# Attention block with a fused feed-forward layer on 8 cores: query slabs that take row statistics and values from the key slabs

## Chip, cores and metric

One Trainium2 chip, all eight cores. Cores 2b and 2b+1 share batch row b: core parity p takes every second group of 256 query rows. Each core computes the keys and values of the whole sequence of its batch row for itself; nothing is exchanged. The metric is the device time in microseconds of the slowest core.

## What is computed

x has the shape (4, 8192, 1024). The reference, cut to what matters (`_layernorm` is a plain layer norm without weights):

```python
h = _layernorm(x)
q, k, v = h @ Wq, h @ Wk, h @ Wv
scores = where(causal, q @ k.T / 32, -inf)
out = layer_norm(softmax(scores) @ v + v, gamma, beta)
x = x + _layernorm(out @ Wfc + bfc)
g = _layernorm(x)
x = x + _layernorm(g @ base_W.T + base_b + shared(g) + routed_top2(g))
```

`shared` is one low-rank pair of matrices (rank 16), `routed_top2` six more of them, weighted by a router's two largest gates.

## The kernel before

All numbers of lines are those of the profile's kernel.

The program has two stages with a fence between them (`P.fence`, where every engine waits for every other and for all DMAs).

**Stage one** makes q, k and v and stores them in DRAM. It goes over 24 slabs of 512 rows of x, held transposed (128 partitions, 8 chunks of 512 rows): first 16 key slabs (`xkvC`, the whole sequence in order), then 8 query slabs (`xqC`, the 4096 rows that belong to this core's queries). The query rows are a subset of the key rows, loaded a second time. For one slab the steps are, in the names of the code:

- `p0_dma_xs` (L407) loads x in float32 (2 MB) into one half of `xs32`, issued on SP. `p0_dma_xsbf` loads the same rows once more, cast to bf16, into `xsbf` (a single buffer), issued on POOL.
- `p0_stats_mm` (L427): ScalarE squares the slab into `xsq` (L431); TensorE adds up `xsbf` and `xsq` over the 1024 features by 16 matmuls against a column of ones, into `psX` and `psS0`.
- `p0_rows` (L446): a chain of small operations on one partition, to and fro between VectorE and ScalarE, makes r = 1/sqrt(var+eps) (`r_r`) and mean times r (`r_mrb`) for the 512 rows.
- `p0_xhat` (L478): one matmul spreads r over 128 partitions (`psS1`), VectorE multiplies the slab by it in 8 chunks (`xhat`, two buffers).
- `p0_proj` (L495): 8 output groups of 8 matmuls each for k (or q in a query slab), with a ninth matmul per group that takes off the mean (`r_mrb` against the weights' column sums), a copy of each group by VectorE into `kstg` (L517), and a store on SP; then 8 such groups for v into `vstg` (L555), and a store. A query slab stores its v into `voscr`, because the second stage adds v of the query's own row to the attention's output.

The groups go round the four banks of `psBig`, so a group needs the copy of the one four before it. The order in which the steps are handed to the engines is written out by hand, a slab ahead; every engine takes its own in this order:

```python
for t in range(nsl):
    if t + 1 < nsl:
        p0_dma_xsbf(slabs[t + 1])
        p0_stats_mm(slabs[t + 1])
        p0_rows(slabs[t + 1])
    if t + 2 < nsl:
        p0_dma_xs(slabs[t + 2])
    p0_proj(slabs[t])
    if t + 1 < nsl:
        p0_xhat(slabs[t + 1])
```

So TensorE sees, between the v groups of one slab and the first k (or q) group of the next: the matmul that spreads r for the next slab, and the 16 matmuls of the statistics of the slab after that. I call this stretch the gap between two slabs. `Plan.op` finds the waits from the names of the buffers.

**Stage two** goes over 16 groups of 256 queries. For each it walks the key tiles (512 keys) up to the diagonal, loads them from `kscr` and `vscr` into a ring of four, multiplies the last tile by a 0/1 mask (`maskt`), and works the previous group's output projection and feed-forward part in between (`epi_gen`). `load_qv` (L676) loads the group's q (`qscr`) and own v (`vown` from `voscr`) on POOL. On the host `_layouts` cuts x for each core, and makes the mask.

Of the kernel before, what the change touches and what calls it, by code (L numbers as in the profile page):

```python
# [12 lines left out]
D = 1024  # L13
# [156 lines left out]
def _plan(P, ng, n_slab_a, dump, p0_only=False):  # L170
# [30 lines left out]
    if dump:  # L201
        for nm in ("dbg_ov", "dbg_x1", "dbg_f", "dbg_xov", "dbg_a"):
# [6 lines left out]
                          kind=scrkind).ap()  # L209
    qscr = nc.dram_tensor("qscr", [NG, 128, NCH * GQ], BF16,  # L210
                          kind=scrkind).ap()
    voscr = nc.dram_tensor("voscr", [NG, 128, 2 * D], BF16,
                           kind=scrkind).ap()

    with ExitStack() as st:
        def sb(name, shape, dt):
            return st.enter_context(nc.sbuf_tensor("s_" + name, shape, dt))
# [137 lines left out]
        with ExitStack() as st0:  # L355
            def sb0(name, shape, dt):
                return st0.enter_context(
                    nc.sbuf_tensor("s_" + name, shape, dt))
# [22 lines left out]
            r_r = sb0("r_r", [1, 512], F32)  # L381
            r_mr = sb0("r_mr", [1, 512], F32)
            r_mrb = sb0("r_mrb", [1, 1024], BF16)

            for wten, crow, wkey, ckey in (
                    (wq, cwq, "wq", "cwq"), (wk, cwk, "wk", "cwk"),
# [18 lines left out]
                return nc  # L405

            def p0_dma_xs(sl):  # L407
                srcC, tok_off, kdst, vdst, is_q, kdkeys, vdkeys = sl
                buf = (tok_off // KT) % 2
                xo = buf * NCH * 512  # L410
                src_ = srcC[tok_off // KT]
                P.op("sync", lambda e: e.dma_start(
                    out=xs32[:, xo:xo + NCH * 512], in_=src_),
                    writes=[f"xs{buf}"], inc=f"q_xs{buf}", inc_by=16,
                    dma=True)

            def p0_dma_xsbf(sl):
                srcC, tok_off, kdst, vdst, is_q, kdkeys, vdkeys = sl
                buf = (tok_off // KT) % 2
                src_ = srcC[tok_off // KT]  # L420
                P.op("pool", lambda e: e.dma_start(
                    out=xsbf[:], in_=src_),
                    writes=["xsbf"], inc=f"q_xsbf{buf}", inc_by=16,
                    dma=True)

            def p0_stats_mm(sl):
                srcT, tok_off, kdst, vdst, is_q, kdkeys, vdkeys = sl  # L427
                buf = (tok_off // KT) % 2
                xo = buf * NCH * 512
                xq_ = xsq  # L430
                P.op("act", lambda e: e.activation(  # L431
                    out=xq_[:], in_=xs32[:, xo:xo + NCH * 512],
                    func=AF.Square), reads=[f"xs{buf}"],
                    writes=["xsq"])
                for i in range(NCH):
                    P.op("pe", MM(psX[0:1, 0:512], onescol[:],
                                  xsbf[:, i * 512:(i + 1) * 512],
                                  i == 0, i == NCH - 1),
                         reads=["onescol", "xsbf"], writes=["psX"])
                for i in range(NCH):  # L440
                    P.op("pe", MM(psS[0][0:1, 0:512], onescol[:],
                                  xq_[:, i * 512:(i + 1) * 512],
                                  i == 0, i == NCH - 1),
                         reads=["onescol", "xsq"], writes=["psS0"])

            def p0_rows(sl):  # L446
                srcT, tok_off, kdst, vdst, is_q, kdkeys, vdkeys = sl
                buf = (tok_off // KT) % 2
                rmu = r_mu[0:1, 0:512]
                rvv = r_var[0:1, 0:512]  # L450
                rrr = r_r[0:1, 0:512]
                rmrb = r_mrb[0:1, buf * 512:(buf + 1) * 512]
                P.op("dve", lambda e: e.tensor_scalar_mul(  # L453
                    out=rmu, in0=psX[0:1, 0:512], scalar1=1.0 / D),
                    reads=["psX"], writes=["r_mu"])
                P.op("dve", lambda e: e.tensor_scalar_mul(
                    out=r_e2[0:1, 0:512], in0=psS[0][0:1, 0:512],
                    scalar1=1.0 / D),
                    reads=["psS0"], writes=["r_e2"])
                P.op("act", lambda e: e.activation(  # L460
                    out=r_mu2[0:1, 0:512], in_=rmu, func=AF.Square),
                    reads=["r_mu"], writes=["r_mu2"])
                P.op("dve", lambda e: e.tensor_sub(
                    out=rvv, in0=r_e2[0:1, 0:512], in1=r_mu2[0:1, 0:512]),
                    reads=["r_e2", "r_mu2"], writes=["r_var"])
                P.op("act", lambda e: e.activation(
                    out=rvv, in_=rvv, func=AF.Ln, bias=cst[0:1, 0:1]),
                    reads=["r_var", "cst"], writes=["r_var"])
                P.op("act", lambda e: e.activation(
                    out=rrr, in_=rvv, func=AF.Exp, scale=-0.5),  # L470
                    reads=["r_var"], writes=["r_r"])
                P.op("dve", lambda e: e.tensor_mul(
                    out=r_mr[0:1, 0:512], in0=rmu, in1=rrr),
                    reads=["r_mu", "r_r"], writes=["r_mr"])
                P.op("dve", lambda e: e.tensor_copy(out=rmrb,
                                                    in_=r_mr[0:1, 0:512]),
                     reads=["r_mr"], writes=[f"r_mrb{buf}"])

            def p0_xhat(sl):
                srcT, tok_off, kdst, vdst, is_q, kdkeys, vdkeys = sl  # L480
                buf = (tok_off // KT) % 2
                xo = buf * NCH * 512
                rrr = r_r[0:1, 0:512]
                P.op("pe", MM(psS[1][:, 0:512], onesf[:], rrr, True, True),
                     reads=["onesf", "r_r"], writes=["psS1"])
                for i in range(NCH):
                    P.op("dve", lambda e, i=i: e.tensor_mul(  # L487
                        out=xhat[:, buf * NCH * 512 + i * 512:
                                 buf * NCH * 512 + (i + 1) * 512],
                        in0=xs32[:, xo + i * 512: xo + (i + 1) * 512],  # L490
                        in1=psS[1][:, 0:512]),
                        reads=[f"xs{buf}", "psS1"],
                        writes=[f"xhat{buf}_{i}"])

            def p0_proj(sl):  # L495
                srcT, tok_off, kdst, vdst, is_q, kdkeys, vdkeys = sl
                buf = (tok_off // KT) % 2
                xh = lambda i: xhat[:, buf * NCH * 512 + i * 512:
                                    buf * NCH * 512 + (i + 1) * 512]
                rmrb = r_mrb[0:1, buf * 512:(buf + 1) * 512]  # L500
# [31 lines left out]
                else:  # L532
                    P.op("sync", lambda e, kdst=kdst: e.dma_start(
                        out=kdst, in_=kstg[:]),
                        reads=["kstg"], writes=list(kdkeys),
                        inc="q_kstg", inc_by=16, dma=True)
                for s4 in range(4):
                    for h in range(2):
                        bank = BIGK[(s4 * 2 + h) % 4]
                        bs = ((s4 * 2 + h) % 4) * 512  # L540
                        for i in range(NCH):
# [15 lines left out]
                                     s4 * D + (h + 1) * 512],  # L557
                            in_=psBig[:, bs:bs + 512]),
                            reads=[bank], writes=["vstg"])
                if is_q:  # L560
                    t2 = tok_off // KT
                    for u in range(2):
                        P.op("sync", lambda e, u=u, t2=t2: e.dma_start(
                            out=voscr[2 * t2 + u],
                            in_=vstg[:, u * 2 * D:(u + 1) * 2 * D]),
                            reads=["vstg"], writes=[vdkeys[u]],
                            inc="q_vstg", inc_by=16, dma=True)
                else:
                    P.op("sync", lambda e, vdst=vdst: e.dma_start(
                        out=vdst, in_=vstg[:]),  # L570
                        reads=["vstg"], writes=list(vdkeys),
                        inc="q_vstg", inc_by=16, dma=True)

            slabs = []
            for t in range(n_slab_a):
                slabs.append((dr["xkvC"], t * KT, kscr[t], vscr[t], False,
                              [f"kscr{t}"], [f"vscr{t}"]))
            for s in range(n_slab_b):
                slabs.append((dr["xqC"], s * KT, None, None, True,
                              [f"qscr{2 * s}", f"qscr{2 * s + 1}"],  # L580
                              [f"voscr{2 * s}", f"voscr{2 * s + 1}"]))
            nsl = len(slabs)
            if nsl:
                p0_dma_xs(slabs[0])
# [91 lines left out]
        def load_qv(g):  # L676
            if g >= ng:
# [6 lines left out]
                inc=f"q_qt{gb}", inc_by=16, dma=True)  # L684
            P.op("pool", lambda e, g=g, gb=gb: e.dma_start(
                out=vown[:, gb * 2 * D:(gb + 1) * 2 * D],
                in_=voscr[g]),
                reads=[f"voscr{g}"], writes=[f"vo{gb}"],
                inc=f"q_vo{gb}", inc_by=16, dma=True)

        def load_x0(g):
# [423 lines left out]
def _layouts(inputs, core):  # L1115
# [3 lines left out]
    rows = np.concatenate([  # L1119
        np.arange(GQ) + GQ * (2 * j + p) for j in range(NG)])  # L1120
    xq = np.ascontiguousarray(xb[rows])
    kq = np.arange(KT)[:, None]
    qq = np.arange(GQ)[None, :]
    mask = (kq <= qq + GQ * p).astype(np.float32)
    f32 = lambda a: np.ascontiguousarray(np.asarray(a, dtype=np.float32))
    def chunked(a):
        t = a.shape[0]
# [1 line left out]
            a.T.reshape(NCH, 128, t // KT, KT).transpose(2, 1, 0, 3)  # L1129
            .reshape(t // KT, 128, NCH * KT))  # L1130
    return {
        "xkvC": chunked(xb),
        "xqC": chunked(xq),
        "xq": xq,
        "wq": f32(inputs["L0_attn_Wq"]),
# [38 lines left out]
```

How the kernel before makes its waits and increments, by code:

```python
            def run(eng):  # L144
                for waits, drain, fn, inc, inc_by in self.ops[name]:
                    for s, v in waits:
                        eng.wait_ge(sems[s], v)
                    if drain:
                        eng.drain()
                    inst = fn(eng)
                    if inc is not None:
                        inst.then_inc(sems[inc], inc_by)
```

## Time and profile before

| | us |
|---|---|
| runs shown | 2985.93 and 3123.72, median 3054.83 |
| the profiled execution, its own time | 2986.96 |
| its span on the slowest core (core 2) | 2985.4 |
| spans of the eight cores | 2969.6 to 2985.4 |
| stage one on core 2, first statistics to first key tile load | 118 to 1107.8 |
| stage two on core 2 | 1107.8 to 2985.4 |

The span runs from a core's first instruction to its last; the profiled execution's time lies 1.56 us above it. The rows further down come from core 2 unless their heading names another core. In a row of a timeline, the number of a group (x8) says how many instructions of the same kind are merged into it, and the bracket is the idle time of the engine just before, with what ended it.

### The profile page before, as it was taken

Reading aid. Unit: us, or ns where it says so; the run is one execution under the profiler, and the core shown is the slowest. Engines: PE = TensorE matmul, PEld = TensorE weight load, DVE = VectorE, ACT = ScalarE, POOL = GpSimd, SP = SyncE. Lnnn points to the kernel's source line nnn. Section 1 sums busy time; section 2 is a strip of 40 time slices with the busy share of each in tenths; the row PEclk is TensorE's granted clock in tenths of the full one; section 3 lists DMA queues with packets and bytes.
Section 4 is the critical chain, followed back from the end, with each engine's and each line's share of the span. In section 5 each row is a group of like instructions: output and inputs, shape, how many; then the busy total and the mean of one; then the engine's idle time right before and its main releaser. Section 6 shows DMA issues by size and latency. Waiting matters only on the chain.

```text
span 2985.4 us, 38633 instructions; the slowest of 8 cores (2969.6 to 2985.4 us)
## 1 busy us (share of the span) xinstructions
PE 2439.9 (82%) x13704; PEld 1237.5 (41%) x13957; DVE 1113.5 (37%) x2243; ACT 543.4 (18%) x1058; POOL 65.9 (2%) x110
## 2 busy tenths in 40 slices
PE   0599999999999977756777888888887989888863
PEld 0133333333333325323434545545455555555541
DVE  1244444544445524342433433332223232323333
ACT  0111111111111102111212222222222222222211
POOL 1000000000000000000000000000000000000000
PEclk9799999999999989878878899999899999999986
DMA  9544444443444224011222423525344444553610
GB/s 167 111 119 125 130 134 141 127 131 117 132 129 141 90 93 170 29 60 54 99 85 71 156 99 114 200 82 198 112 158 171 167 171 156 184 198 113 214 55 14
DMA packets 78636, 374.48 MB, mean 125 GB/s; under 512 B 9216, under 2 KB 26112, under 8 KB 45680
## 3 DMA queue, kind: packets, MB, share of 16 engines
q1 hardware_dynamic: 52352, 285.23, 26.2%
q0 software_dynamic: 26096, 86.77, 13.2%
q8 instruction: 115, 1.88, 0.3%
q14 instruction: 73, 0.60, 0.1%
HBM read 341.29 MB, written 67.11 MB: 137 GB/s over the span
## 4 chain that ended last, share of the span: by engine, by line
PE 68%; DVE 17%; issue 4%; ACT 3%; DMA 3%; DVEq 2%; ACTq 1%; POOL 0%; SPq 0%; POOLq 0%
PE psBig L258 38%; PE psS L258 27%; DVE s_xhat L487 4%; DVEq L149 2%; DVE s_sm L704 2%; DVE s_sm L707 2%; DVE s_xovT L733 2%; PE psT L728 2%; DMA s_wv<-wv 1%; DMA s_bbrow<-baseb 1%; DVE s_xov L720 1%; ACT s_sm L713 1%; PE psX L258 1%; DVE s_tscr L720 1%; DVE s_x1buf L790 1%
## 5 line engine op out<-in xcount | busy, mean ns | idle before, releaser
L258 PE MATMUL psS<-s_qtile,s_ktile 128*128 128x256 bf16 x4352 | 601.5, 284 | 149.5 <-ACT s_ptb L1018 89.0
L258 PE MATMUL psBig<-s_vtile,s_ptb 128*128 128x512 bf16 x2026 | 553.4, 394 | 41.7 <-DVE s_ptb L1023 21.0
L258 PEld LDWEIGHTS psS<-s_qtile,s_ktile 128*128 128x128 bf16 x4352 | 405.0, 101 | 235.2 <-issue 176.3
L1018 ACT ACTIVATE s_ptb<-psS,s_cst 128x256 bf16<-128x256 f32 x544 | 258.0, 474 | 642.4 <-PE psS L258 629.7
L258 PE MATMUL psBig<-s_wv,s_xhat 128*128 128x512 bf16 x1512 | 363.5, 380 | 1.3
L258 PEld LDWEIGHTS psBig<-s_vtile,s_ptb 128*128 128x128 bf16 x2176 | 216.3, 101 | 193.5 <-issue 59.0
L258 PE MATMUL psBig<-s_xhat,s_wk 128*128 128x512 bf16 x992 | 249.3, 384 | 18.4 <-DVE s_xhat L487 13.9
L555 DVE CAST s_vstg<-psBig 128x512 bf16<-128x512 f32 x192 | 132.9, 692 | 280.3 <-PE psBig L258 278.8
L258 PEld LDWEIGHTS psBig<-s_wv,s_xhat 128*128 128x128 bf16 x1536 | 134.4, 98 | 179.5 <-issue 43.5
L720 DVE TENSOR_SCALAR s_tscr<-s_astg,s_sm 128x1024 f32<-128x1024 f32 x64 | 52.0, 813 | 410.3 <-ACT s_sm L717 410.3
L517 DVE CAST s_kstg<-psBig 128x512 bf16<-128x512 f32 x192 | 132.9, 692 | 155.1 <-PE psBig L258 146.5
L728 PE MATMUL psT<-s_identb,s_xov 128*128 128x128 bf16 x512 | 49.4, 255 | 147.6 <-DVE s_xov L720 147.6
L258 PEld LDWEIGHTS psX<-s_onescol,s_ptb 128*128 128x128 bf16 x1088 | 109.5, 101 | 138.0 <-issue 16.9
L258 PEld LDWEIGHTS psBig<-s_xhat,s_wk 128*128 128x128 bf16 x1024 | 90.2, 98 | 150.0 <-issue 66.2
L733 DVE COPY s_xovT<-psT 128x128 bf16<-128x128 bf16 x512 | 115.3, 225 | 98.3 <-PE psT L728 62.3
L704 DVE BATCH_NORM_STATS2 s_sm<-s_astg 128x6 f32<-128x512 f32 x64 | 44.5, 695 | 264.3 <-ACT s_astg L950 145.7
L487 DVE TENSOR_TENSOR s_xhat<-s_xs,psS 128x512 bf16<-128x512 f32 x192 | 131.9, 687 | 20.5 <-PE psS L258 3.7
L258 PE MATMUL psS<-s_bwt,s_xovT 128*128 128x512 bf16 x497 | 133.0, 412 | 6.8 <-DVE s_wh_sb L918 5.8
L258 PE MATMUL psBig<-s_xhat,s_wq 128*128 128x512 bf16 x496 | 126.7, 387 | 12.5 <-DVE s_xhat L487 10.3
L460 ACT ACTIVATE s_r_mu<-s_r_mu 1x512 f32<-1x512 f32 x24 | 15.1, 629 | 666.0 <-DVE s_r_mu L453 666.0
L431 ACT ACTIVATE s_xsq<-s_xs 128x4096 bf16<-128x4096 f32 x24 | 86.8, 3617 | 187.0 <-DMA s_xs<-xkvC 119.9
L258 PE MATMUL psS<-s_wfc,s_xovT 128*128 128x512 bf16 x496 | 119.2, 382 | 1.1 <-ACT s_ptb L1018 0.8
(137 smaller groups left out, 1645.5 us busy)
## 6 DMA issues: line engine op xcount, KB each, us to landing
s_ktile<-kscr SPq DMA_DIRECT2D x88, 1024.0 KB, 6.0
s_vtile<-vscr SPq DMA_DIRECT2D x88, 1024.0 KB, 5.5
s_xs<-xkvC SPq DMA_DIRECT2D x16, 2048.0 KB, 12.5
s_xsbf<-xkvC POOLq DMA_DIRECT2D x16, 1024.0 KB, 13.2
kscr<-s_kstg SPq DMA_DIRECT2D x16, 1024.0 KB, 3.8
vscr<-s_vstg SPq DMA_DIRECT2D x16, 1024.0 KB, 4.5
s_xs<-xqC SPq DMA_DIRECT2D x8, 2048.0 KB, 12.0
s_x0g<-xq POOLq DMA_DIRECT2D x16, 1024.0 KB, 7.2
```

Source lines behind the costliest of these rows:

```text
L149: eng.drain()
L258: return lambda t: t.matmul(out=o, lhsT=l, rhs=r, start=start, stop=stop)
L431: P.op("act", lambda e: e.activation(out=xq_[:], in_=xs32[:, xo:xo + NCH * 512], func=AF.Square), reads=[f"xs{buf}"], writes=["xsq"])
L487: P.op("dve", lambda e, i=i: e.tensor_mul(out=xhat[:, buf * NCH * 512 + i * 512: buf * NCH * 512 + (i + 1) * 512], in0=xs32[:, xo + i * 51 ...
L517: P.op("dve", lambda e, o=o: e.tensor_copy(out=kstg[:, o * 512:(o + 1) * 512], in_=psBig[:, (o % 4) * 512:(o % 4 + 1) * 512]), reads=[bank ...
L555: e.tensor_copy(out=vstg[:, s4 * D + h * 512: s4 * D + (h + 1) * 512], in_=psBig[:, bs:bs + 512]),
L704: P.op("dve", lambda e: e.bn_stats(out=sm[:, 0:6], in_=src_ap[:, 0:512]), reads=list(src_keys), writes=["sm_b0"])
L707: P.op("dve", lambda e: e.bn_stats(out=sm[:, 6:12], in_=src_ap[:, 512:1024]), reads=list(src_keys), writes=["sm_b1"])
L720: P.op("dve", lambda e: e.tensor_scalar(out=dst_ap, in0=src_ap, scalar1=sm[:, 12:13], scalar2=sm[:, 15:16], op0=ALU.subtract, op1=ALU.mult ...
L728: P.op("pe", lambda t, i=i: t.transpose(out=psT[:, i * 128:(i + 1) * 128], in_=src[:, i * 128:(i + 1) * 128], identity=identb[:]), reads=l ...
L733: P.op("dve", lambda e, i=i, qb=qb: e.tensor_copy(out=xovT[:, i * GQ + qb * 128: i * GQ + qb * 128 + 128], in_=psT[:, i * 128:(i + 1) * 128]),
L1018: P.op("act", lambda e, psSm=psSm, m=m: e.activation(out=pt_ap(m), in_=psSm[:, 0:256], func=AF.Exp, scale=SCALE, bias=cst[:, 1:2]), reads= ...
```

## The change

The key slabs are taken in another order of rows: in each 512 rows of `xkvC` this core's own 256 query rows come first and the other parity's 256 rows second. Query slab s holds exactly the first halves of key slabs 2s and 2s+1. The slabs are interleaved: key slab 0, key slab 1, query slab 0, key slab 2, key slab 3, query slab 1, and so on, 24 as before. A query slab then

- loads no bf16 copy, has no square and no statistics matmuls, and gets `r_r` and `r_mrb` by two copies from `hold_r` and `hold_m`, which its two key slabs have filled by two more copies each (1 x 256);
- computes no v; the second stage reads `vown` from the first half of the key tile's rows in `vscr`. `voscr` is gone.

The buffers alternate by the place in the new order instead of the slab's number. The mask follows the new order of keys: lower triangle for the first 256 keys of the diagonal tile, all p for the second 256.

```diff
@@ p0_dma_xsbf, p0_stats_mm
+                if is_q:
+                    return
+                buf = idx % 2
@@ p0_rows
+                if is_q:
+                    rmrb_ = r_mrb[0:1, buf * 512:(buf + 1) * 512]
+                    P.op("dve", lambda e: e.tensor_copy(
+                        out=r_r[0:1, 0:512], in_=hold_r[0:1, 0:512]),
+                        reads=["hold_r0", "hold_r1"], writes=["r_r"])
+                    P.op("dve", lambda e, rmrb_=rmrb_: e.tensor_copy(
+                        out=rmrb_, in_=hold_m[0:1, 0:512]),
+                        reads=["hold_m0", "hold_m1"], writes=[f"r_mrb{buf}"])
+                    return
...
+                hp = (tok_off // KT) % 2
+                P.op("dve", lambda e, hp=hp: e.tensor_copy(
+                    out=hold_r[0:1, hp * 256:(hp + 1) * 256],
+                    in_=rrr[0:1, 0:256]),
+                    reads=["r_r"], writes=[f"hold_r{hp}"])
+                P.op("dve", lambda e, hp=hp: e.tensor_copy(
+                    out=hold_m[0:1, hp * 256:(hp + 1) * 256],
+                    in_=r_mr[0:1, 0:256]),
+                    reads=["r_mr"], writes=[f"hold_m{hp}"])
@@ p0_proj, after the k or q groups and their store
+                if is_q:
+                    return
                 for s4 in range(4):
...
-                if is_q:
-                    t2 = tok_off // KT
-                    for u in range(2):
-                        P.op("sync", lambda e, u=u, t2=t2: e.dma_start(
-                            out=voscr[2 * t2 + u],
-                            in_=vstg[:, u * 2 * D:(u + 1) * 2 * D]),
-                            reads=["vstg"], writes=[vdkeys[u]],
-                            inc="q_vstg", inc_by=16, dma=True)
@@ the slabs
+            order = []
+            for s in range(n_slab_b):
+                order += [("kv", 2 * s), ("kv", 2 * s + 1), ("q", s)]
@@ load_qv
-                in_=voscr[g]),
-                reads=[f"voscr{g}"], writes=[f"vo{gb}"],
+                in_=vscr[g][:, 0:2 * D]),
+                reads=[f"vscr{g}"], writes=[f"vo{gb}"],
@@ _layouts
+    xkv = np.ascontiguousarray(
+        xb.reshape(NG, 2, GQ, D)[:, [p, 1 - p]].reshape(SEQ, D))
+    mask = np.concatenate([
+        (i256[:, None] <= i256[None, :]).astype(np.float32),
+        np.full((GQ, GQ), float(p), dtype=np.float32)], axis=0)
-        "xkvC": chunked(xb),
+        "xkvC": chunked(xkv),
```

TensorE, the gap between the first and the second key slab, before (`s_onescol` is the column of ones, `s_onesf` the row that spreads r, `s_cwv` and `s_cwk` the column sums of the weights):

```order
L258 MATMUL psBig<-s_wv,s_xhat 128x512 x8
L258 MATMUL psBig<-s_cwv,s_r_mrb 128x512
L258 MATMUL psS<-s_r_r,s_onesf 128x512
L258 MATMUL psX<-s_xsbf,s_onescol 1x512 x8
L258 MATMUL psS<-s_xsq,s_onescol 1x512 x8
L258 MATMUL psBig<-s_xhat,s_wk 128x512 x8
L258 MATMUL psBig<-s_r_mrb,s_cwk 128x512
```

The same place in the changed kernel:

```order
L255 MATMUL psBig<-s_wv,s_xhat 128x512 x8
L255 MATMUL psBig<-s_cwv,s_r_mrb 128x512
L255 MATMUL psS<-s_r_r,s_onesf 128x512
L255 MATMUL psBig<-s_xhat,s_wk 128x512 x8
L255 MATMUL psBig<-s_r_mrb,s_cwk 128x512
```

The statistics that stood here are those of the slab after the second key slab; that is a query slab now and has none. The same holds for the gap ahead of every second key slab (8 of them) and ahead of the last slab. Ahead of every query slab but the last, and of the first key slab of each later pair, the 16 matmuls stand as before.

VectorE, the first query slab before (`s_xhat` its scaled input, `s_kstg` and `s_vstg` the copies of its q and v; the five rows of the chain between belong to the slab after it):

```order
L487 TENSOR_TENSOR s_xhat<-s_xs,psS 128x512 x8
L453 TENSOR_SCALAR s_r_mu<-psX 1x512
L456 TENSOR_SCALAR s_r_e<-psS 1x512
L463 TENSOR_TENSOR s_r_var<-s_r_e,s_r_mu 1x512
L472 TENSOR_TENSOR s_r_mr<-s_r_mu,s_r_r 1x512
L475 CAST s_r_mrb<-s_r_mr 1x512
L517 CAST s_kstg<-psBig 128x512 x8
L555 CAST s_vstg<-psBig 128x512 x8
```

The first query slab in the changed kernel:

```order
L508 TENSOR_TENSOR s_xhat<-s_xs,psS 128x512 x8
L465 TENSOR_SCALAR s_r_mu<-psX 1x512
L468 TENSOR_SCALAR s_r_e<-psS 1x512
L475 TENSOR_TENSOR s_r_var<-s_r_e,s_r_mu 1x512
L484 TENSOR_TENSOR s_r_mr<-s_r_mu,s_r_r 1x512
L487 CAST s_r_mrb<-s_r_mr 1x512
L491 COPY s_hold_r<-s_r_r 1x256
L495 CAST s_hold_m<-s_r_mr 1x256
L538 CAST s_kstg<-psBig 128x512 x8
L508 TENSOR_TENSOR s_xhat<-s_xs,psS 128x512 x8
```

The 8 copies of v are gone, and the two copies into the hold rows stand at the end of the chain, ahead of the first copy of the slab's q.

SP, the queue that issues the loads of x and the stores, around two query slabs before:

```order
L569 DMA vscr<-s_vstg 128x4096
L412 DMA s_xs<-xqC 128x4096
L524 DMA qscr<-s_kstg 1024x1x256 x2
L563 DMA voscr<-s_vstg 128x2048 x2
L412 DMA s_xs<-xqC 128x4096
```

And around the first query slab in the changed kernel:

```order
L583 DMA vscr<-s_vstg 128x4096
L411 DMA s_xs<-xkvC 128x4096
L545 DMA qscr<-s_kstg 1024x1x256 x2
L411 DMA s_xs<-xqC 128x4096
L554 DMA kscr<-s_kstg 128x4096
```

The load of x that is issued at the start of a query slab is that of the second key slab after it, and only the query slab's q groups now lie between its issue and the place of its statistics on TensorE.

## Rows read from the trace of the kernel before

**Rows 1.** Page, the chain that ended last, by engine and by line.

```profile
PE 68%; DVE 17%; issue 4%; ACT 3%; DMA 3%; DVEq 2%; ACTq 1%; POOL 0%; SPq 0%; POOLq 0%
```

**Rows 2.** Windows of TensorE, the two stages (busy, instructions, granted clock, DMA share, GB/s).

```profile
118.00:1107.80 989.80, 944.74 (x3809) 0.99 0.42 123
1107.80:2985.40 1877.60, 1471.14 (x9819) 0.89 0.36 126
```

**Rows 3.** Timeline of SP's issues, last query slabs (start us, us, line, what).

```profile
1002.16 1.25 SPq L524 DMA_DIRECT2D qscr<-s_kstg  x2
1019.36 0.80 SPq L563 DMA_DIRECT2D voscr<-s_vstg  x2
1042.40 1.25 SPq L524 DMA_DIRECT2D qscr<-s_kstg  x2
1059.60 0.80 SPq L563 DMA_DIRECT2D voscr<-s_vstg  x2
1085.96 1.79 SPq L524 DMA_DIRECT2D qscr<-s_kstg  x2
1103.16 0.80 SPq L563 DMA_DIRECT2D voscr<-s_vstg  x2
```

**Rows 4.** Timeline of the gap ahead of the second key slab.

```profile
168.94 1.02 PE L258 MATMUL psS<-s_r_r,s_onesf 1*128 1x512 f32 x2
...
170.10 6.14 DVE L487 TENSOR_TENSOR s_xhat<-s_xs,psS 128x512 bf16<-128x512 f32 x8 [0.17 <-PE psS L258]
...
171.61 1.89 PE L258 MATMUL psS<-s_xsq,s_onescol 128*1 128x512 bf16 x8
...
176.33 0.33 SPq L412 DMA_DIRECT2D s_xs<-xkvC  x1
...
176.39 0.38 PE L258 MATMUL psBig<-s_xhat,s_wk 128*128 128x512 bf16 x1 [0.40 <-DVE s_xhat L487]
```

**Rows 5.** Windows of TensorE: a gap with statistics, the last gap without, and behind it.

```profile
1018.50:1026.00 7.50, 6.39 (x25) 1.00 0.36 142
1058.50:1066.00 7.50, 3.79 (x9) 0.77 0.35 141
1066.00:1070.00 4.00, 3.80 (x10) 0.50 0.00 0
1070.00:1075.00 5.00, 5.00 (x17) 0.72 0.00 0
1075.00:1081.00 6.00, 5.84 (x26) 1.00 0.00 0
```

**Rows 6.** Timeline of the last gap and the first groups behind it.

```profile
1062.09 0.38 PE L258 MATMUL psBig<-s_xhat,s_wq 128*128 128x512 bf16 x1 [0.40 <-DVE s_xhat L487]
1062.38 3.81 DVE L487 TENSOR_TENSOR s_xhat<-s_xs,psS 128x512 bf16<-128x512 f32 x5 [0.44 <-issue]
...
1067.39 3.59 PE L258 MATMUL psBig<-s_xhat,s_wq 128*128 128x512 bf16 x8
...
1071.45 2.54 PE L258 MATMUL psBig<-s_xhat,s_wq 128*128 128x512 bf16 x8
```

**Rows 7.** Timeline of SP's issues on core 0, the last two query slabs.

```profile
1034.22 1.25 SPq L524 DMA_DIRECT2D qscr<-s_kstg  x2
...
1076.37 1.25 SPq L524 DMA_DIRECT2D qscr<-s_kstg  x2
```

**Rows 8.** Timeline behind the gap of rows 4: end of VectorE's chain, fifth group.

```profile
181.08 0.41 DVE L475 CAST s_r_mrb<-s_r_mr 1x512 bf16<-1x512 f32 x1
...
181.59 3.04 DVE L517 CAST s_kstg<-psBig 128x512 bf16<-128x512 f32 x4
...
183.46 0.82 PE L258 MATMUL psBig<-s_xhat,s_wk 128*128 128x512 bf16 x3
```

**Rows 9.** The loads of x: ScalarE's square after the load of rows 4, all landings.

```profile
188.90 3.62 ACT L431 ACTIVATE s_xsq<-s_xs 128x4096 bf16<-128x4096 f32 x1 [8.73 <-DMA s_xs<-xkvC]
...
DMA to landing us min/median/max: 10.9/12.3/18.6
```

More of the change, by code:

```diff
@@ L211, in _plan @@
                           kind=scrkind).ap()
-    voscr = nc.dram_tensor("voscr", [NG, 128, 2 * D], BF16,
-                           kind=scrkind).ap()
     with ExitStack() as st:
@@ L383, in _plan @@
             r_mrb = sb0("r_mrb", [1, 1024], BF16)
+            hold_r = sb0("hold_r", [1, 512], F32)
+            hold_m = sb0("hold_m", [1, 512], BF16)
             for wten, crow, wkey, ckey in (
@@ L407, in p0_dma_xs @@
             def p0_dma_xs(sl):
-                srcC, tok_off, kdst, vdst, is_q, kdkeys, vdkeys = sl
-                buf = (tok_off // KT) % 2
+                srcC, tok_off, kdst, vdst, is_q, kdkeys, vdkeys, idx = sl
+                buf = idx % 2
                 xo = buf * NCH * 512
@@ L417, in p0_dma_xsbf @@
             def p0_dma_xsbf(sl):
-                srcC, tok_off, kdst, vdst, is_q, kdkeys, vdkeys = sl
-                buf = (tok_off // KT) % 2
+                srcC, tok_off, kdst, vdst, is_q, kdkeys, vdkeys, idx = sl
+                if is_q:
+                    return
+                buf = idx % 2
                 src_ = srcC[tok_off // KT]
@@ L426, in p0_stats_mm @@
             def p0_stats_mm(sl):
-                srcT, tok_off, kdst, vdst, is_q, kdkeys, vdkeys = sl
-                buf = (tok_off // KT) % 2
+                srcT, tok_off, kdst, vdst, is_q, kdkeys, vdkeys, idx = sl
+                if is_q:
+                    return
+                buf = idx % 2
                 xo = buf * NCH * 512
@@ L446, in p0_rows @@
             def p0_rows(sl):
-                srcT, tok_off, kdst, vdst, is_q, kdkeys, vdkeys = sl
-                buf = (tok_off // KT) % 2
+                srcT, tok_off, kdst, vdst, is_q, kdkeys, vdkeys, idx = sl
+                buf = idx % 2
+                if is_q:
[7 more added lines that the diff above has]
+                    return
                 rmu = r_mu[0:1, 0:512]
@@ L477, in p0_rows @@
                      reads=["r_mr"], writes=[f"r_mrb{buf}"])
+                hp = (tok_off // KT) % 2
[7 more added lines that the diff above has]
+                    reads=["r_mr"], writes=[f"hold_m{hp}"])
             def p0_xhat(sl):
-                srcT, tok_off, kdst, vdst, is_q, kdkeys, vdkeys = sl
-                buf = (tok_off // KT) % 2
+                srcT, tok_off, kdst, vdst, is_q, kdkeys, vdkeys, idx = sl
+                buf = idx % 2
                 xo = buf * NCH * 512
@@ L495, in p0_proj @@
             def p0_proj(sl):
-                srcT, tok_off, kdst, vdst, is_q, kdkeys, vdkeys = sl
-                buf = (tok_off // KT) % 2
+                srcT, tok_off, kdst, vdst, is_q, kdkeys, vdkeys, idx = sl
+                buf = idx % 2
                 xh = lambda i: xhat[:, buf * NCH * 512 + i * 512:
@@ L536, in p0_proj @@
                         inc="q_kstg", inc_by=16, dma=True)
+                if is_q:
+                    return
                 for s4 in range(4):
@@ L559, in p0_proj @@
                             reads=[bank], writes=["vstg"])
-                if is_q:
-                    t2 = tok_off // KT
-                    for u in range(2):
-                        P.op("sync", lambda e, u=u, t2=t2: e.dma_start(
-                            out=voscr[2 * t2 + u],
-                            in_=vstg[:, u * 2 * D:(u + 1) * 2 * D]),
-                            reads=["vstg"], writes=[vdkeys[u]],
-                            inc="q_vstg", inc_by=16, dma=True)
-                else:
[L569 to L581, printed above, removed]
+                P.op("sync", lambda e, vdst=vdst: e.dma_start(
+                    out=vdst, in_=vstg[:]),
+                    reads=["vstg"], writes=list(vdkeys),
+                    inc="q_vstg", inc_by=16, dma=True)
+            order = []
+            for s in range(n_slab_b):
+                order += [("kv", 2 * s), ("kv", 2 * s + 1), ("q", s)]
+            for t in range(2 * n_slab_b, n_slab_a):
+                order.append(("kv", t))
+            slabs = []
+            for idx, (kind, t) in enumerate(order):
+                if kind == "kv":
+                    slabs.append((dr["xkvC"], t * KT, kscr[t], vscr[t],
+                                  False, [f"kscr{t}"], [f"vscr{t}"], idx))
+                else:
+                    slabs.append((dr["xqC"], t * KT, None, None, True,
+                                  [f"qscr{2 * t}", f"qscr{2 * t + 1}"],
+                                  [], idx))
             nsl = len(slabs)
@@ L1121, in _layouts @@
     xq = np.ascontiguousarray(xb[rows])
-    kq = np.arange(KT)[:, None]
-    qq = np.arange(GQ)[None, :]
-    mask = (kq <= qq + GQ * p).astype(np.float32)
+    xkv = np.ascontiguousarray(
+        xb.reshape(NG, 2, GQ, D)[:, [p, 1 - p]].reshape(SEQ, D))
+    i256 = np.arange(GQ)
+    mask = np.concatenate([
+        (i256[:, None] <= i256[None, :]).astype(np.float32),
+        np.full((GQ, GQ), float(p), dtype=np.float32)], axis=0)
     f32 = lambda a: np.ascontiguousarray(np.asarray(a, dtype=np.float32))
```

## Prediction

> **What bounds the kernel now.** I read the chain of waits first, then the two stages as windows, then SP's issues as a clock for the slabs, and last the timeline of one gap between slabs. The chain lies on TensorE for 68% of the span [rows 1]. The windows divide that: in stage one TensorE is busy 944.74 of 989.80 us at a granted clock of 0.99, with the DMA engines at 0.42; in stage two it is busy for less of the time (1471.14 of 1877.60) at 0.89 [rows 2]. The change takes instructions out of stage one alone, and there TensorE itself is the bound, so matmuls that leave it should shorten the stage, where they stand on its path.
>
> SP stores q when the q groups of a slab are done, and v when the v groups are. From store to store the reader finds the rhythm: 1002.16 to 1042.40 is 40.24 us for a slab, 1002.16 to 1019.36 is 17.20 us for its 8 v groups [rows 3], 2.15 us a group. The rest, 40.24 - 2 x 17.20 = 5.84 us, is what the gap adds. In the gap [rows 4] the matmul that spreads r starts at 168.94; VectorE can scale only after it, and its 8 chunks run from 170.10 for 6.14 us. TensorE fills the time with the statistics, then does the first k group as fast as VectorE delivers: its eighth matmul starts at 176.39 and had waited for VectorE. So VectorE sets the length of the gap, and the statistics stand in its shadow.
>
> **The change part by part.** The sum is made against the profiled execution, 2986.96 us. The two runs shown have their median at 3054.83; the lower one, 2985.93, is the one that the profiled execution agrees with.
>
> *The v groups of the query slabs.* They go 8 times, 17.20 us each; all three v parts in rows 3 show the same number, and each lies on TensorE without a wait. 8 x 17.20 = 137.6 us off the path. VectorE's copies behind them were in TensorE's shadow, and so were voscr's stores. Behind a query slab the next gap begins at once, with the last q group's copy where the last v group's was.
>
> *The statistics matmuls of the query slabs.* 8 x 16 matmuls go, but by rows 4 the gap does not get shorter for it: TensorE would only wait longer for VectorE's chunks. I count 0 for the work itself, and then a price, because the stretch gets thin. The trace holds this very case once: the last gap, ahead of slab 23, has no statistics, since no slab follows. In a gap with them TensorE is busy 6.39 of 7.50 us at a clock of 1.00; in that last gap 3.79 of 7.50 us, and the clock falls: 0.77 on average in the gap, 0.50 (1.2 GHz, the lower level) in the four us behind it, full again only by 1075 [rows 5]. The first whole group behind it takes 1071.45 - 1067.39 = 4.06 us instead of 2.15 [rows 6]. The store comes 1085.96 - 1042.40 = 43.56 us after the one before, 3.32 us more than the rhythm [rows 3]. On core 0 the same two stores stand 1076.37 - 1034.22 = 42.15 apart, 1.91 more [rows 7]. The gap ahead of the second key slab of each pair becomes like this: 8 new ones (the one ahead of the last slab has it already). Core 2's case includes a pause of VectorE of 0.44 us that the change need not bring [rows 6], so I take 2.0 us, near the lower row: 8 x 2.0 = 16 us back. The ends I keep are 0 and 3.32 a gap, 0 and 26.6 us in all.
>
> The Trainium skill (TensorE: Matmul & The Clock Gate, section "HAM oscillation — how this bites in real kernels") puts a fall of the clock down to one long idle gap of TensorE, such as a wait for a transfer. No idle piece of the last gap is long (0.40 before a matmul in rows 6), so by that rule the price would be 0 and the sum 2849.4. The trace differs, with 0.50 in rows 5; the same page's "A second HAM failure mode: psum-queue depth-cycling", which lets many short pauses do the same, agrees with it.
>
> *The copies into and out of the hold rows.* A key slab adds two at the end of VectorE's chain, ahead of the copy that frees the first bank. The chain's last cast starts at 181.08 and the k copies at 181.59, 0.51 us a step [rows 8], and each k copy takes 3.04 / 4 = 0.76. Two steps of 0.51 at most (the new ones are half as long) put the first copy's end at 181.59 + 1.02 + 0.76 = 183.37; the fifth group, which needs that bank, started at 183.46. I count 0. Should a step take 0.77, the group would be 0.42 late, in 16 slabs 6.7 us. The two copies of a query slab replace a longer chain: 0.
>
> *The loads.* A query slab is now 40.24 - 17.20 = 23.04 us long, and the load of x issued at its start must be there, squared, when its statistics are due. Counted from the spreading matmul at 168.94, the load is issued at 7.39 [rows 4]; its square starts at 188.90, 12.57 later, and takes 3.62 [rows 9]: ready at 23.58. Due: 23.04 + (171.61 - 168.94) = 25.71. It is in time by 2.13 us. With the longest landing of all, 18.6 [rows 9], it is 3.9 late, of which the 1.1 us that TensorE idles in a gap anyway [rows 5] hide some: 2.8 us at 7 places, 20 us. I count 0, because the median of 12.3 is the nearer row and the transfers per time do not rise (8 of 24 bf16 loads and all voscr stores go).
>
> *The second stage* keeps its instructions; q and own v are loaded in the same sizes from DRAM. 0.
>
> Sum: 2986.96 - 137.6 + 16 = 2865.4; forecast 2865 us, 0.959 of before.
>
> **The rivals.**
>
> *No price in the thin gaps.* If the clock holds in a gap without statistics, the time is 2986.96 - 137.6 = 2849.4. For it: no idle piece there is above about a microsecond. Against: cores 2 and 0 both show the price in the one such gap there is.
>
> *Everything dear.* 3.32 a gap, late copies and late loads: 2849.4 + 26.6 + 6.7 + 20 = 2903. For it: core 2, the slowest, had 3.32; the slack of copies (0.1) and loads (2.13) is small. Against: the median landing.
>
> *Transfers set the pace.* If the loads that used to hide under 40 us cannot be had in 23, a query slab stays as long as before; then 7 of 8 savings go: 2986.96 - 17.2 + 16 = 2986, no change. It takes landings of some 30 us. Against: 18.6 at most, DMA engines at 0.42.
>
> *The clock stays down.* If it does not come back within three groups, as in rows 5, but stays at 0.50 through the key slab, each of its 16 groups costs 4.06 - 2.15 = 1.91 more, 30.6 a slab, and 8 slabs 244: 2849.4 + 244 = 3094, slower. It turns from gain to loss at 17.20 / 1.91 = 9 groups. For it: matmuls ran densely at 0.50 for 4 us in rows 5. Against: the clock was full by 1075 there.
>
> **How the numbers follow.** Forecast (2858 to 2876) 0.62, no price 0.12, everything dear or a part of it (2877 to 2908) 0.17, transfers 0.05, clock stays down 0.04. Faster by over 2% (about what a measurement can tell from no change; below 2927) are the first three, 0.91; within 2% 0.05; slower 0.04. The range goes from 2849.4 less some 6 us for the difference between executions (the cores alone lie 2969.6 to 2985.4) to 2903 and the same 5 more: 2843 to 2908.
>
> **What would show it.** Right: v stores gone from query slabs and two q stores 23 us behind the v store ahead of them; stage one about 868 us instead of 990; ahead of each second key slab a clock under 0.8 and a slab of 42 to 43.6 us; other gaps at 1.00; stage two within 10 us of 1877.60. Wrong: a key slab's thin gap at a clock of 1.00; TensorE waiting for the square behind a query slab for more than a microsecond; a stage two that differs by more than 15 us, which none of my terms holds.

## The result and the profile after

The changed kernel is faster: 0.960 of the kernel before, with a 95% interval of 0.9588 to 0.9613. Its executions lie at 2862.89 to 2871.07 us and those of before at 2981 to 2987, leaving out those in which the cores of a die ran at a lower clock, as cores 4 to 7 did in the profiled execution of the changed kernel, so that its rows are read from cores 0 to 3. The forecast was 2865 us, 0.959.

The two stages as windows, changed kernel, core 2 (busy, instructions, granted clock, DMA share, GB/s), to be held against [rows 2]:

```profile
118.00:980.10 862.10, 807.73 (x3106) 0.94 0.41 121
980.10:2847.40 1867.30, 1458.31 (x9819) 0.90 0.37 127
```

Stage one went from 989.80 to 862.10 us; stage two differs by 10 us, which is no more than its cores differ among themselves (1868.6 to 1877.5 us on cores 0 to 3 before, 1867.3 to 1880.9 after). The mean clock of stage one fell from 0.99 to 0.94. TensorE does less, and does it a little slower: both are in the forecast.

SP's issues, changed kernel, core 2, the first two key slabs behind the start, the first query slab and the key slab behind it, and the end of the stage; to be held against [rows 3]:

```profile
164.81 0.33 SPq L583 DMA_DIRECT2D vscr<-s_vstg  x1
171.13 0.33 SPq L411 DMA_DIRECT2D s_xs<-xkvC  x1
190.04 0.32 SPq L554 DMA_DIRECT2D kscr<-s_kstg  x1
207.24 0.32 SPq L583 DMA_DIRECT2D vscr<-s_vstg  x1
213.56 0.33 SPq L411 DMA_DIRECT2D s_xs<-xkvC  x1
230.28 1.31 SPq L545 DMA_DIRECT2D qscr<-s_kstg  x2
...
270.88 0.33 SPq L583 DMA_DIRECT2D vscr<-s_vstg  x1
...
948.13 0.32 SPq L583 DMA_DIRECT2D vscr<-s_vstg  x1
974.18 1.24 SPq L545 DMA_DIRECT2D qscr<-s_kstg  x2
```

From store to store: the second key slab 207.24 - 164.81 = 42.43 us, the query slab 230.28 - 207.24 = 23.04, the key slab behind it 270.88 - 230.28 = 40.60, the last query slab 974.18 - 948.13 = 26.05. The 40.60 hold a pause of VectorE (0.45 us, the bracket of its row at 233.07 below). The 17.20 us of the v groups are gone in full from the query slab, and the second key slabs pay, as does the last query slab, which paid before too.

The clock there, changed kernel, core 2: the gap ahead of the second key slab (165.5 to 173), what follows, and two gaps with statistics (206 and 231); to be held against [rows 5]:

```profile
165.50:173.00 7.50, 5.32 (x10) 0.51 0.53 176
173.00:176.00 3.00, 3.00 (x8) 0.51 0.90 366
176.00:180.00 4.00, 4.00 (x18) 1.00 0.43 184
206.00:214.70 8.70, 7.58 (x31) 1.00 0.78 183
231.00:239.00 8.00, 6.74 (x28) 1.00 0.94 203
```

The lower level (0.51) holds through the thin gap, the one without statistics, and for one group behind it; in these two gaps with statistics the clock is 1.00. The same stretch as a timeline, against [rows 4, 6]:

```profile
164.90 6.15 DVE L508 TENSOR_TENSOR s_xhat<-s_xs,psS 128x512 bf16<-128x512 f32 x8 [0.17 <-PE psS L255]
165.73 0.59 PE L255 MATMUL psBig<-s_xhat,s_wk 128*128 128x512 bf16 x1 [0.98 <-DVE s_xhat L508]
...
171.19 0.59 PE L255 MATMUL psBig<-s_xhat,s_wk 128*128 128x512 bf16 x1 [0.19 <-DVE s_xhat L508]
...
172.25 3.59 PE L255 MATMUL psBig<-s_xhat,s_wk 128*128 128x512 bf16 x8
```

VectorE's 8 multiplications take 6.15 us as before. The slow matmuls between them cost little, because each waits for VectorE anyway; the price is the whole group at 172.25, which takes 3.59 us instead of 1.90, and what stands next to it. No idle piece of TensorE in this gap is longer than 0.98 us; in the last gap of before the longest was 0.99, not the 0.40 that the prediction names.

The copies and the load that I had costed at nothing, changed kernel, core 2, the query slab's start and the gap behind it (a row's bracket is the idle time before it):

```profile
218.81 0.28 DVE L491 COPY s_hold_r<-s_r_r 1x256 f32<-1x256 f32 x1
219.18 0.28 DVE L495 CAST s_hold_m<-s_r_mr 1x256 bf16<-1x256 f32 x1
...
226.47 3.62 ACT L434 ACTIVATE s_xsq<-s_xs 128x4096 bf16<-128x4096 f32 x1 [9.07 <-DMA s_xs<-xkvC]
...
231.88 1.89 PE L255 MATMUL psS<-s_xsq,s_onescol 128*1 128x512 bf16 x8
...
233.07 3.81 DVE L508 TENSOR_TENSOR s_xhat<-s_xs,psS 128x512 bf16<-128x512 f32 x5 [0.45 <-issue]
```

A hold copy is 0.28 us, a step of 0.37. The load issued at 213.56 is squared at 226.47 + 3.62 = 230.09, and its sums start at 231.88 without a wait: in time by 1.8 us.

Statistics in the gap do not always keep the clock. Changed kernel, core 1, the same gap as the last one above:

```profile
237.19 3.81 DVE L508 TENSOR_TENSOR s_xhat<-s_xs,psS 128x512 bf16<-128x512 f32 x5 [0.44 <-issue]
...
241.77 3.48 PE L255 MATMUL psBig<-s_xhat,s_wk 128*128 128x512 bf16 x8
```

VectorE pauses there as on core 2, and the first whole group behind the gap takes 3.48 us, the slab 42.23. On core 2 the clock stayed at 1.00 in spite of the pause. What decides it is not shown.

### The profile page after: what moved, and what is told of

Read it like the earlier page. It is cut to its first block, busy times and chain, and to the rows that moved or that the text cites. A ratio compares the mean times of both kernels' runs of the same rounds, so it can differ in the third digit from the quotient of the medians.

```text
span 3026.8 us, 37023 instructions; the slowest of 8 cores (2847.4 to 3026.8 us)
## 1 busy us (share of the span) xinstructions
PE 2514.1 (83%) x13253; PEld 1218.9 (40%) x13253; DVE 1058.6 (35%) x2187; ACT 498.7 (16%) x1026; POOL 61.5 (2%) x102
## 4 chain that ended last, share of the span: by engine, by line
PE 68%; DVE 17%; issue 4%; DMA 3%; ACT 3%; DVEq 2%; ACTq 1%; POOL 0%; SPq 0%; POOLq 0%
PE psBig L255 38%; PE psS L255 27%; DVE s_xhat L508 4%; DVEq L149 2%; DVE s_sm L724 2%; DVE s_xovT L753 2%; DVE s_sm L727 2%; PE psT L748 2%; DMA s_wv<-wv 1%; DMA s_bbrow<-baseb 1%; DVE s_xov L740 1%; ACT s_sm L733 1%; DVE s_tscr L740 1%; DVE s_x1buf L810 1%; DVE s_x1buf L985 1%
## 5 line engine op out<-in xcount | busy, mean ns | idle before, releaser
L255 PE MATMUL psS<-s_qtile,s_ktile 128*128 128x256 bf16 x4352 | 619.1, 291 | 148.5 <-ACT s_ptb L1038 85.3
L255 PE MATMUL psBig<-s_vtile,s_ptb 128*128 128x512 bf16 x2176 | 611.3, 408 | 31.0 <-DVE s_ptb L1043 19.3
L255 PE MATMUL psBig<-s_xhat,s_wk 128*128 128x512 bf16 x1024 | 319.7, 455 | 22.8 <-DVE s_xhat L508 22.8
L255 PE MATMUL psBig<-s_wv,s_xhat 128*128 128x512 bf16 x1024 | 288.2, 433 | 0.0
L578 DVE CAST s_vstg<-psBig 128x512 bf16<-128x512 f32 x128 | 88.6, 692 | 237.6 <-PE psBig L255 237.6
L255 PEld LDWEIGHTS psBig<-s_wv,s_xhat 128*128 128x128 bf16 x1024 | 97.7, 106 | 151.0 <-issue 145.4
L255 PE MATMUL psBig<-s_xhat,s_wq 128*128 128x512 bf16 x512 | 149.3, 439 | 3.8 <-DVE s_xhat L508 3.8
L255 PE MATMUL psS<-s_wfc,s_xovT 128*128 128x512 bf16 x512 | 131.5, 403 | 0.8 <-ACT s_ptb L1038 0.8
L434 ACT ACTIVATE s_xsq<-s_xs 128x4096 bf16<-128x4096 f32 x16 | 57.9, 3617 | 426.8 <-DMA s_xs<-xkvC 426.7
L733 ACT ACTIVATE s_sm<-s_sm,s_cst 128x1 f32<-128x1 f32 x128 | 37.7, 295 | 446.7 <-DVE s_sm L730 444.0
```

The costliest lines, as they stand in the source:

```text
L255: return lambda t: t.matmul(out=o, lhsT=l, rhs=r, start=start, stop=stop)
L578: e.tensor_copy(out=vstg[:, s4 * D + h * 512: s4 * D + (h + 1) * 512], in_=psBig[:, bs:bs + 512]),
L733: P.op("act", lambda e: e.activation(out=sm[:, 14:15], in_=sm[:, 13:14], func=AF.Ln, bias=cst[:, 0:1]), reads=["sm_mv", "cst"], writes=["s ...
```

## The experiments

Ratios are against the kernel before, run on the same chip. My theory: the whole gain is the v groups; the statistics matmuls left out save nothing, since VectorE sets the length of the gap, and their absence lets the clock fall. The rivals: leaving out the statistics has a worth of its own; or the longer second key slabs have another cause, such as the copies or a late load.

**Filling the thin gaps.** The sums of the added matmuls are never read.

```diff
+            def p0_fill():
+                for i in range(NCH):
+                    P.op("pe", MM(psX[0:1, 0:512], onescol[:],
+                                  wk[:, i * 512:(i + 1) * 512],
...
+                for i in range(NCH):
+                    P.op("pe", MM(psS[0][0:1, 0:512], onescol[:],
+                                  wv[:, i * 512:(i + 1) * 512],
...
@@ p0_stats_mm
                 if is_q:
+                    p0_fill()
                     return
@@ the loop: ahead of the last slab, too
+                    else:
+                        p0_fill()
```

> The changed kernel, with 16 matmuls of the weights against the column of ones, their sums never read, put into the 9 gaps that have no statistics (ahead of each second key slab and of the last slab). If the thin gap's price is the clock's: a granted clock of 1.00 through these gaps, second key slabs at 40.24 us instead of 42.1 to 42.9, the last query part at 23.04 instead of 26.04, in all 8 x 2.15 + 3.0 = 20 us less than the changed kernel's 2865.5, about 2845.5 us. If the price comes from something else in these gaps (the copies of the hold rows, a late load): no change, 2865. If the extra matmuls do not stand in VectorE's shadow: 9 x 3.5 = 31 us more, less the 20, about 2877.

Measured: 2840.75 and 2846.98 us, ratio 0.9527 (0.9493 to 0.9561). The gap of the second key slab and what follows it, core 5 of this kernel:

```profile
167.50:175.00 7.50, 6.54 (x28) 1.00 0.34 141
175.00:179.00 4.00, 4.00 (x19) 1.00 0.76 266
```

The clock stays at 1.00, all second key slabs take 40.24 us (40.60 where VectorE pauses), the last query part 23.05. 144 matmuls more, nothing else changed, and the kernel is (0.9600 - 0.9527) x 2986 = 22 us faster. That rules out the copies and the load as the cause, which are still there, and shows that the matmuls stand in VectorE's shadow.

**The v groups back, statistics still left out.**

```diff
@@ p0_proj
-                if is_q:
-                    return
                 for s4 in range(4):
...
+                if is_q:
...
+                        P.op("sync", lambda e, u=u, t2=t2: e.dma_start(
+                            out=voscr[2 * t2 + u],
...
+                    return
```

> The changed kernel, with the query slabs computing and storing their v as before, so that only the statistics are left out. If the v groups carry the whole gain, 8 x 17.2 = 137.6 us come back: 2865.5 + 137.6 = 3003 us, which is slower than the kernel before (2987) by the price of the thin gaps. If the statistics left out had a worth of their own (8 x 3.5 us of matmuls): 2987 - 28 = 2959 us or less.

Measured: 2999.99 to 3002.67 us, ratio 1.0058 (1.0033 to 1.0082). SP's issues of its core 7, from the first query slab to the second key slab of the next pair:

```profile
232.64 1.29 SPq L547 DMA_DIRECT2D qscr<-s_kstg  x2
249.84 0.80 SPq L586 DMA_DIRECT2D voscr<-s_vstg  x2
...
290.08 0.32 SPq L592 DMA_DIRECT2D vscr<-s_vstg  x1
...
332.36 0.32 SPq L592 DMA_DIRECT2D vscr<-s_vstg  x1
```

17.20 us for v as in [rows 3], 40.24 for the first key slab, 42.28 for the second. So one half of the change, alone, makes the kernel slower by 0.6%, little but clear of the interval, although it takes away 128 matmuls, 8 squares and 8 loads. The rival with a worth of their own (2959 us or less) is out.

**The statistics back, v left out.** The query slabs load the bf16 copy, square and sum as before; the hold rows are gone.

```diff
@@ p0_dma_xsbf, p0_stats_mm
-                if is_q:
-                    return
@@ p0_rows
-                if is_q:
...
-                    return
...
-                    out=hold_r[0:1, hp * 256:(hp + 1) * 256],
...
-                    out=hold_m[0:1, hp * 256:(hp + 1) * 256],
```

> The changed kernel, with the query slabs computing their own statistics as before (square, bf16 load, 16 matmuls, chain), no hold rows; v stays left out. If the statistics stand in VectorE's shadow and their matmuls keep the clock up: 2865.5 - 8 x 2.15 = 2848 us, second key slabs at 40.24 us; the last gap stays as it is. If leaving them out is worth what their matmuls take: 2865.5 + 28 = 2893 us. If the additional loads are late in the short query slabs: waits for the square ahead of key slabs, some us each, up to 2880.

Measured: 2847.14 to 2852.63 us, ratio 0.9548 (0.9526 to 0.9569). Key slabs take 40.24 us, query slabs 23.04; around one VectorE pause three slabs are up to 1.6 us longer, and the last query slab, whose gap is still thin, takes 24.6 to 26.1. The 8 additional squares and loads show nowhere. The other half of the change is thus worth more alone than both halves together.

**The multiplications moved into the slab before.** If VectorE sets the gap, the way out is to let it work ahead; `xhat` has two buffers and `r_r` is ready early in the slab before.

```diff
@@ p0_proj, behind the copy of k or q group o
+                    if nxt is not None:
+                        if is_q and o == 3 or not is_q and o == NCH - 1:
+                            p0_xhat(nxt, "spread")
+                        elif is_q and o > 3:
+                            p0_xhat(nxt, (2 * (o - 4), 2 * (o - 4) + 1))
@@ p0_proj, behind the copy of a v group
+                        if nxt is not None:
+                            p0_xhat(nxt, (s4 * 2 + h,))
@@ the loop
-                    p0_proj(slabs[t])
-                    if t + 1 < nsl:
-                        p0_xhat(slabs[t + 1])
+                    p0_proj(slabs[t],
+                            slabs[t + 1] if t + 1 < nsl else None)
```

> The changed kernel, with the matmul that spreads r and VectorE's 8 multiplications for the next slab moved into the slab before it (one after each v group; in a query slab two after each of the last four q groups). If VectorE's multiplications set the length of the gap: a gap with statistics shrinks from 5.84 to about 4.4 us (spread 0.94 and statistics 3.5), 15 of them, 21 us; a gap without from some 8 to 0.9 us with the clock at 1.00, 9 of them, 65 us; 2865.5 - 86 = 2780 us. If something else sets it (the bank's copies, the loads): 2846 us or more.

Measured: 2815.56 to 2840.85 us, ratio 0.9471 (0.94 to 0.9541). Better, but by (0.9600 - 0.9471) x 2986 = 39 us: more than half of the expected 86 is missing. (The expectation counts 15 gaps with statistics; there are 14, a difference of 1 us.) Second key slabs take 35.58 us and the last query slab 17.51, as expected; the key slabs behind a query slab take 37.9 behind the seventh of them and 40.3 to 45.9 elsewhere. Core 3 of this kernel, the timeline behind the first query slab:

```profile
228.33 1.52 SPq L554 DMA_DIRECT2D qscr<-s_kstg  x2
...
229.20 0.53 POOL L422 DMA_DIRECT2D s_xsbf<-xkvC  x1 [21.08 <-PE psX L255]
...
230.01 1.16 SPq L411 DMA_DIRECT2D s_xs<-xqC  x1
...
243.15 3.04 DVE L542 CAST s_kstg<-psBig 128x512 bf16<-128x512 f32 x4 [7.36 <-DMA qscr<-s_kstg]
243.99 3.57 PE L255 MATMUL psBig<-s_xhat,s_wk 128*128 128x512 bf16 x8 [5.00 <-DVE s_kstg L542]
```

A new wait has come up. With the gap closed the copies of k are due 7.5 us after the store of q out of the same buffer was issued (243.15 - 7.36 - 228.33), and that store, with two loads issued within 2 us behind it, needs until 243.15. In the changed kernel (core 2) the stores out of this buffer land in 3.6 to 5.5 us, here in up to 14.1. VectorE waits 7.36 us, TensorE 5.00 for its bank, and the clock is down to the lower level behind it. Behind the seventh query slab, whose key slab takes 37.9, there is no bf16 load, since no key slab is left to be loaded:

```profile
840.76 1.23 SPq L554 DMA_DIRECT2D qscr<-s_kstg  x2
...
842.33 1.07 SPq L411 DMA_DIRECT2D s_xs<-xqC  x1
...
848.25 2.26 DVE L542 CAST s_kstg<-psBig 128x512 bf16<-128x512 f32 x3
```

The two halves of this store land after 3.5 and 5.3 us, with the float32 load behind them all the same, and the copies of k do not wait.

**q staged in v's buffer,** which is free in a query slab:

```diff
+                stg = vstg if is_q else kstg
+                skey = "vstg" if is_q else "kstg"
                     P.op("dve", lambda e, o=o, stg=stg: e.tensor_copy(
-                        out=kstg[:, o * 512:(o + 1) * 512],
+                        out=stg[:, o * 512:(o + 1) * 512],
```

> The kernel with the early multiplications (e4_early), with q staged in v's buffer instead of k's. In e4_early the first copy of k behind a query slab waited for the store of q out of the same buffer, and the slabs there took 41 to 45 us where the last of them took 37.9. If that buffer is the cause: all these slabs at 37.9 us, some 35 to 45 us less than e4_early, about 2778 us. If the late load of x behind the query slab is the cause: TensorE waits for the square instead, and the slabs stay at 41 us or more, about 2805 us or more.

Measured: 2780.71 and 2792.93 us. SP's issues of its core 2 have q stored out of the other buffer, and the slab lengths read from such rows are 35.57, 22.17 and 38.24 us, over and over, on all cores (the longest key slab is 39.80). The stores of q are as slow as they were in k's buffer, up to 15.5 us on core 2, but no copy of k waits for them. Sharing the buffer was the cause of the wait, not a late load of x. Run again for an interval:

> e5_early_vstg again, unchanged, for an interval: two executions of it lie at 2780.71 and 2792.93 against 2986 before, so a ratio between 0.930 and 0.937 is expected. A ratio above 0.9395 would say that it is no better than e6_early_vstg_stats.

Measured: 2776.70 to 2786.39 us, ratio 0.9318 (0.930 to 0.9337). Stage one on core 5, from the same start as above:

```profile
118.00:898.00 780.00, 766.23 (x3173) 0.99 0.45 134
```

TensorE is busy for 766 of 780 us, at a clock of 0.99. This version beats both kernels. It lies (0.9600 - 0.9318) x 2986 = 84 us below the changed kernel, where 86 had been expected of the early multiplications.

**The same with the query slabs' own statistics.**

> The same with the query slabs computing their own statistics (as in e3_stats_back). With VectorE's multiplications no longer in the gap, nothing hides the 16 matmuls: the second key slabs take 35.6 + 3.4 = 39.0 us instead of 35.6, 8 x 3.4 = 27 us more than e5_early_vstg, about 2805 us; leaving out the statistics, a loss of 17 us in the changed kernel, would here be a gain of 27. If something else still hides them or the clock still asks for them: the same as e5_early_vstg or less. If the 8 additional bf16 loads are late: more than 2820 us.

Measured: 2802.78 to 2808.93 us, ratio 0.9395 (0.9381 to 0.9409). SP's issues of its core 2, a second key slab from store to store:

```profile
168.65 0.33 SPq L574 DMA_DIRECT2D vscr<-s_vstg  x1
...
207.45 0.32 SPq L574 DMA_DIRECT2D vscr<-s_vstg  x1
```

38.80 us against 35.58 without them: 3.22 a slab, 26 us over 8, as expected. Going by the ratios (their intervals allow some 7 us either way), leaving out the statistics costs (0.9600 - 0.9548) x 2986 = 16 us where VectorE sets the gap, and brings (0.9395 - 0.9318) x 2986 = 23 us where it does not.

## Why the prediction was right

- *v groups, 137.6 us off:* on core 2 the query slabs are 22.97 to 23.04 us long, 40.24 - 17.20; the last one, with its thin gap, takes 26.05. The two halves run apart bear it out: with v back the kernel is 137 us slower than the changed one, 3002.4 against 2865.4 (medians).
- *Statistics matmuls worth nothing, then a price of 2.0 us a gap:* on core 2 the 8 second key slabs take 42.36 to 42.86 us, 340.1 in all, 18.1 more than 8 x 40.24; I had 16. Some 0.7 of it are two pauses of VectorE, which the filled kernel has as well. That the clock is the price is shown by the filled gaps, not only argued: with the matmuls put back and nothing else the price is 0.
- *The copies, 0:* 0.28 us each and no group late: on core 2 key slabs with statistics in their gap take 40.24 us, or 40.60 where VectorE pauses.
- *The loads, 0:* in time by 1.8 us, at the first of the places, where I had 2.13. The rival with late loads and everything dear (2903) did not come; but its place was the right one to look at, since with the gap shortened the first new wait arose among these same transfers, at a buffer that I had not named.
- *Stage two, 0:* 1867.30 against 1877.60 on core 2, just outside the 10 us that I had named as a sign of being right. That is core 2 alone: the mean of cores 0 to 3 is 1874.5 us before and 1875.2 after.
- The rival without a price (2849.4) is what the kernel takes once the gaps are filled (2840.75 to 2846.98, where the last gap is filled as well). The clock that stays down (3094) did not come: on core 2 the first whole group behind each of the 8 gaps ahead of a second key slab takes 4.04 to 4.06 us instead of 2.15, the second at most 2.31, the third 2.15. Transfers as the pace (2986) did not come either.

Core 2's stage one fell by 127.7 us where 121.6 were due, but core 2 is no measure of it: it reached its first store of v 5.2 us earlier than before, at 164.81 instead of 170.01, while cores 0, 1 and 3 reached it 0.6 to 2.4 us later. From that store to the first key tile load the four cores fell by 119.7, 118.5, 122.6 and 120.0 us.

So the sum is right to within 3 us, and part of that closeness is luck, since terms that it lacked cancel. On the one side stands the price, dearer than 16 us, and the last gap: the prediction took it to stay as it is, but on cores 0, 1 and 3 it cost 1.9 to 2.0 us before, and 3.0 after. On the other side stand clock drops of before that the prediction's rows did not show: with statistics in the gap, at a pause of VectorE, one slab on each core took 42.2 us, and on core 2 two. In the changed kernel core 1 has one such slab (42.23), cores 0, 2 and 3 have none. My statement that other gaps run at 1.00 was too strong by these.

## What to carry to other kernels

Before costing a removed instruction at its duration, ask what ends the stretch it stands in: leaving out the same statistics cost 16 us where VectorE set the stretch, and brought 23 where it did not. Ask, too, what the stretch looks like without them, because TensorE's clock can hang on work that costs nothing: here 144 matmuls whose sums nobody reads made the kernel 22 us faster. And when a gap is closed, look at once for the buffer that it had kept free: the first try lost more than half of its gain to a staging buffer whose store was still under way.

## What was not expected of the hardware

A store of q goes out in two halves of 512 KB. In the changed kernel (core 2) the halves land in 3.6 to 5.5 us; there the bf16 load is issued 1.7 us behind the second half and the float32 load 5.7 us behind it. With the early multiplications (core 3) the bf16 load comes 0.2 to 0.3 us behind it and the float32 load 1.0 to 2.3, and the second half takes 12.5 to 14.1 us; with the float32 load alone, 0.99 us behind, it took 5.3. So the bf16 load right behind the store goes with the long landing; whether it alone would do it is not shown.

In the changed kernel (core 2) the clock was at its lower level from the first matmul of the thin gap on (0.59 us at 165.73, behind dense matmuls), while in the one such gap of the trace before the third was still at the full level at 1062.09 [rows 6]. The slow matmuls inside the gap cost little, since VectorE paced either; the price was 2.12 to 2.62 us here and 3.32 there, on the same core.
